# Attention over a click history: one input of the one-hot compare and of the row weighting in PSUM

## What was changed

The exponentials `e9` move from SBUF to columns of the PSUM tile that holds the scores. The counting row `iota` is copied once, by ScalarE, into columns of the PSUM tile `psM0` of the dense layer, and the compare reads that copy. Waits keep TensorE's writes and VectorE's reads of the same PSUM tile apart: TensorE waits for the pooled sum before it writes scores, and for the compare before it writes `psM0` for a group; VectorE waits until ScalarE has read the dense layer before it compares.

```diff
-        e9 = sb("e9", [P, SLOTS + 1])
...
+        e9 = psS[:, 32:32 + SLOTS + 1]
+        iota_ps = psM0[:, 2 * P:3 * P]
...
+            act.activation(iota_ps, iota, ACT.Copy)
             act.activation(bias_last[:, :], psM0[0:D, 0:1], ACT.Identity, bias=b0[0:D, :]).then_inc(bias_read, 1)
...
-                act.activation(e9[:, :], score9[:, :], ACT.Exp, bias=neg_max[:, :]).then_inc(weighted, 1)
+                act.activation(e9, score9[:, :], ACT.Exp, bias=neg_max[:, :]).then_inc(weighted, 1)
...
             def permute(g):
 
-                pe.wait_ge(pick_ready, g + 1)
                 pe.wait_ge(moved_ready, g + 1)
...
                 if kind == 0:
+                    pe.wait_ge(pick_ready, g + 1)
                     pe.matmul(psM0[:, 0:P], w_last[:, :], itemT[0:D, bass.ds(g * P, P)], start=True, stop=True
                               ).then_inc(last_l1, 1)
...
                 pe.wait_ge(scores_read, t + 1)
+                pe.wait_ge(pooled, t + 2)
...
-            dve.memset(e9[:, :], 1.0)
+            dve.memset(e9, 1.0)
...
                     pick[:, :, :], rank[:, :].rearrange("p (g o) -> p g o", o=1).broadcast_to([P, G1, P]),
-                    iota.rearrange("p (o q) -> p o q", o=1).broadcast_to([P, G1, P]), ALU.is_equal
+                    iota_ps.rearrange("p (o q) -> p o q", o=1).broadcast_to([P, G1, P]), ALU.is_equal
                     ).then_inc(pick_ready, 1)
 
+            dve.wait_ge(bias_read, 1)
             pick_group()
...
                                   rows_x[:, bass.ds(other, 1), :, :].rearrange("p o j f -> p (o j) f"),
-                                  e9[:, :].rearrange("p (j o) -> p j o", o=1).broadcast_to([P, SLOTS + 1, AW]),
+                                  e9.rearrange("p (j o) -> p j o", o=1).broadcast_to([P, SLOTS + 1, AW]),
                                   ALU.mult).then_inc(soft_step, 1)
...
                 dve.wait_ge(rank_step, g + 1)
+                dve.wait_ge(m0_ready, g * 2 + 2)
                 pick_group()
```

## The program it belongs to

```python
hist = hist_W[history_seq]                       # 2048 x 200 x 64
t = i_emb[:, None, :]
tb = jnp.broadcast_to(t, hist.shape)
feat = jnp.concatenate([hist, tb, hist * t, hist - t], axis=-1)
h = jax.nn.relu(feat @ aW0 + ab0)
h = jax.nn.relu(h @ aW1 + ab1)
scores = (h @ aW2 + ab2)[..., 0]
pad_mask = history_seq == 0
scores = jnp.where(pad_mask, jnp.float32(-1000000000.0), scores)
w = jax.nn.softmax(scores, axis=-1)
pooled = jnp.einsum('bl,bld->bd', w, hist)
x = jnp.concatenate([u_emb, i_emb, c_emb, d_emb, user_dense, item_dense, pooled], axis=-1)
h = jax.nn.relu(x @ mW0 + mb0)
h = jax.nn.relu(h @ mW1 + mb1)
logit = (h @ mW2 + mb2)[..., 0]
return jax.nn.sigmoid(logit)
```

## Baseline

| | |
|---|---|
| time, median of 3 runs (lowest to highest) | 1108.54 us (1106.11 to 1109.11) |
| the profiled execution's own time / its span | 1115.64 us / 1113.4 us |
| busy share: GpSimd / TensorE / VectorE / ScalarE | 73% / 70% / 61% / 37% |
| mean granted TensorE clock, share of full | 0.827 |
| chain that ended last: GpSimd's gathers / issue | 42% / 23% of the span |
| one-hot compare (`pick`) | 17 times, mean 2154 ns |
| row weighting (`prod`) | 108 times, mean 771 ns |

### Its profile

One profiled execution on the slowest core, in us unless ns is written; L12 is line 12 of the kernel. 1 busy time (PEld: TensorE's weight loads), 2 busy tenths in 40 slices (PEclk: granted clock), 3 DMA queues, 4 the chain that ended last, 5 costly groups with the idle time before them and its releaser, 6 DMA issues.

```text
span 1113.4 us, 16995 instructions
## 1 busy us (share of the span) xinstructions
PE 780.3 (70%) x3417; PEld 442.5 (40%) x3418; DVE 676.8 (61%) x2055; ACT 407.9 (37%) x909; POOL 809.2 (73%) x812
## 2 busy tenths in 40 slices
PE   3247886675765786678778767766677878767776
PEld 1124343353433444335344434434344544434443
DVE  7677766356564674756657574646666475756544
ACT  5214543333333343343434333333333333433333
POOL 6737777777777777777777777777777777777750
PEclk9668997779887878877887988778898777888877
DMA  4103411211111111111111111111111111111110
GB/s 136 26 11 25 25 26 24 26 28 24 26 25 25 26 25 26 25 27 26 24 27 26 26 25 26 24 26 26 24 27 24 26 25 26 24 26 24 25 23 0
DMA packets 42759, 30.37 MB, mean 27 GB/s; under 512 B 28848, under 2 KB 28992, under 8 KB 42752
## 3 DMA queue, kind: packets, MB, share of 16 engines
q0 software_dynamic: 25728, 26.40, 14.5%
q1 hardware_dynamic: 17024, 3.90, 1.6%
HBM read 29.79 MB, written 0.01 MB: 27 GB/s over the span
## 4 chain that ended last, share of the span: by engine, by line
POOL 42%; issue 23%; PE 5%; POOLq 4%; DVE 2%; ACT 1%; DMA 1%; DVEq 0%; ACTq 0%; SPq 0%
POOL hist_in L435 42%; POOLq L452 3%; DMA hist_in<-in_table,idx 1%; PE psL L668 1%; PE psL L740 1%; PE psT L656 1%; PE psL L673 1%; DVE hot L1115 0%; PE psL L747 0%; POOLq L457 0%; PE psS L769 0%; PE psV L723 0%; ACT h L544 0%; POOLq L450 0%; DVE prod L1049 0%
## 5 line engine op out<-in xcount | busy, mean ns | idle before, releaser
L435 POOL DMA_INDIRECT hist_in<-in_table,idx x804 | 801.9, 997 | 269.9 <-issue 241.6
L656 PE MATMUL psT<-cst,hist_pe 128*128 128x128 f32 x432 | 86.8, 334 | 168.3 <-ACT hist_pe L517 168.2
L668 PE MATMUL psL<-itemT,aw 128*128 (+1 forms) x216 | 161.6, 841 | 1.9 <-ACT itemT L528 1.2
L1040 DVE TENSOR_TENSOR pT<-psT,itemT 128x512 f32<-128x512 f32 x108 | 74.7, 692 | 139.4 <-ACT hT L559 125.1
L673 PE MATMUL psL<-hT,aw 128*128 128x512 f32 x216 | 150.9, 787 | 0.0
L1049 DVE TENSOR_TENSOR prod<-rows_x,e 128x585 f32<-128x585 f32 x108 | 83.3, 771 | 106.0 <-issue 56.3
L1054 DVE TENSOR_REDUCE rows_x<-prod 128x585 f32 x108 | 129.7, 1201 | 16.8 <-DVE prod L1049 12.2
L656 PEld LDWEIGHTS psT<-cst,hist_pe 128*128 128x128 f32 x432 | 54.9, 163 | 213.7 <-ACT hist_pe L517 194.2
L517 ACT ACTIVATE hist_pe<-hist_in 128x512 f32 (+1 forms) x108 | 67.6, 626 | 168.1 <-SPq L420 149.6
L740 PE MATMUL psL<-pT,aw 128*128 128x512 f32 x214 | 126.3, 675 | 4.0 <-DVE pT L1040 2.2
L747 PE MATMUL psL<-h,aw 128*64 128x256 f32 x428 | 73.6, 424 | 76.2 <-ACT h L544 76.2
(11 more groups left out here) (200 smaller groups left out, 1057.9 us busy)
## 6 DMA issues: line engine op xcount, KB each, us to landing
hist_in<-in_table,idx POOLq DMA_INDIRECT x804, 2.4
idx<-rows_all SPq DMA_DIRECT2D x108, 4.0 KB
hist_nat<-in_history SPq DMA_DIRECT2D x3, 500.0 KB, 6.0
mw<-in_mlp SPq DMA_DIRECT2D x1, 658.5 KB, 7.4
aw<-in_attention SPq DMA_DIRECT2D x1, 420.5 KB, 6.5
cst<-in_consts SPq DMA_DIRECT2D x1, 348.5 KB, 3.2
side_nat<-in_side SPq DMA_DIRECT2D x1, 272.0 KB, 6.7
hist_nat<-in_history SPq DMA_DIRECT2D x1, 100.0 KB, 2.5
```

The costliest lines, as they stand in the source:

```text
L435: pool.indirect_dma_start(out=hist_in[:, p, j, :], out_offset=None, in_=a["table"], in_offset=bass.IndirectOffsetOnAxis(ap=idx[p][:, j:j + ...
L656: ins = pe.transpose(psT[:, q * P:(q + 1) * P], hist_pe[:, q * P:(q + 1) * P], ident)
L668: pe.matmul(psL1[:, :].rearrange("p (q n) -> p q n", q=PAIRS), w_item, item, start=True, stop=False)
L1040: dve.tensor_tensor(pT[:, :].rearrange("p (q n) -> p q n", q=PAIRS), psT[:, :].rearrange("p (q n) -> p q n", q=PAIRS), item, ALU.mult).the ...
```

## Measured

The edit saved 3.3% of the run time.

The changed kernel takes 1071.2 us (median of 4 runs, 1070.36 to 1072.91), the kernel before 1108.61 (4 runs, 1106.11 to 1109.11). The ratio is 0.9669, 95% interval 0.9649 to 0.9689: 37.4 us, or 3.3%, faster.

The account below looks back on a forecast made before the run. GpSimd's 804 gathers were taken to bound the kernel. Compare 24 and weighting 26 us made 50, near the 46 of stretching; with perhaps 5 kept, about 40 us would come off: 1069 us, range 1060 to 1084.

Parts of the forecast that it names:

- the gathers bound the kernel, and the rest would keep up: GpSimd's 804 indirect gathers follow one another without waiting for data; ScalarE waits 149.6 us for rows, so the rest has room.
- a PSUM input releases the gathers: Gathers begun under VectorE operations with two SBUF inputs are stretched; one PSUM input for compare and weighting would end that.
- The compare's term: One-hot compare, one per group, longer than the gather pitch: always catches a gather, 16 x about 1.5 = 24 us.
- The weighting's term: Row weighting of 0.77 us: catches a gather in 0.77/1.24 of 108 cases, for 0.38 us on average, 26 us.
- small two-input operations: VectorE's masks, keys, user and item rows, left unchanged, were to keep perhaps 5 us of the gathers' stretching.
- The forecast of 40 us off the path: Gathers on GpSimd: about 40 us saved, some of it lost where the gathers' consumers become the limit.
- the total stretching of 46 us: All 804 gathers: mean 997 ns against 0.94 us undisturbed, 804 x 0.057 = 46 us.
- the terms' sum, 50: Stretching under compare, 24 us, and weighting, 26 us, added to 50, called near the 46 measured.
- the new waits would be met: Three waits added; the scores' wait for the pooled sum should be met, since VectorE sums before TensorE scores.

## Looking back

### Why the prediction was right

The prediction said 1069 us, faster; 1071.2 were measured. The main cause stands: while VectorE ran the compare or the weighting with both inputs in SBUF, a gather that GpSimd had just begun was held until about the end of the operation, and the gathers set the pace of the kernel. With one input of each in PSUM the 804 gathers went from 801.9 to 762.8 us busy, 39.1 us, and the time fell by 37.4.

Point by point:

- That the gathers bound the kernel, and the rest would keep up: right. Their idle time stayed (269.9 and 268.4 us) and ScalarE still waited 114.3 us for rows. With 782.1, 786.8, 787.3 and 800.7 us of gathers, kernels with part of the change, or with its waits alone, took 1091.30, 1096.67, 1092.40 and 1107.14 us: in every kernel the time is the gathers' busy time and 305 to 310 us more.
- That a PSUM input releases the gathers, read from one gather that began under a product with one PSUM input and took 0.94 us: right, and shown both ways. (In the trace of before 42 gathers began under that product, and none took over 0.95 us.) With all new waits kept and both operands put back in SBUF the kernel took 1107.14 us. With the compare's other input, the ranks, in PSUM instead of the counting row, no compare held a gather either. The Trainium skill, "SBUF — State Buffer", section "Who interferes with whom", says that a VectorE instruction with two SBUF inputs contends with a GpSimd instruction that reads SBUF, since its second input comes through a shared read interface, and that one with at most one SBUF input, outside its two-port modes, doesn't. A gather reads its indices (`idx`) in SBUF, and the traces agree: in the kernel before, compares with two SBUF inputs held 15 gathers for 24.7 us; in the kernels with one of its inputs in PSUM the compare held none. That this read is what is held isn't shown.
- The compare's term, 16 gathers of about 1.5 us, 24 us: right (15 gathers of 1.64 us, 24.7, in the trace of before).
- The weighting's term, 26 us: mis-sized, 14.9 measured. The step that failed is that a weighting of 0.77 us would catch a gather in 0.77/1.24 of its 108 cases (1.24 us is the gathers' pitch), for 0.38 us on average. That took the whole 0.77 us as the time in which a gather is held. In the trace of before, gathers that began 0.06 to 0.58 us after a weighting's start were held, and the time by which they were stretched plus that delay is always 0.64 or 0.65 us; those begun up to 0.03 us after the start, or 0.76 us and later, were not. So a weighting holds gathers begun in about 0.6 us of its time. As an estimate, 0.6/1.245 x 108 = 52 cases at 0.30 us on average make 16 us, against 49 cases and 14.9 us counted.
- That small two-input operations would keep perhaps 5 us: about right. 4.2 us of stretching stayed in all; 3.0 of it lies behind such operations, and 1.1 behind small ones with one tensor input, which the prediction didn't count.
- The forecast of 40 us off the path was taken from the total stretching of 46 us (43.4 when only gathers over 0.963 us are counted) less those 5, not from the two terms, so the weighting's error didn't reach it. That the terms' sum, 50, came out near 46 was luck: they measured 39.6 together, and with the 5 us of the small operations they would have made 55.
- That the new waits would be met: right. TensorE's score matmuls waited 2.1 us in all for the pooled sum, and the waits alone, with both operands back in SBUF, changed the time by 0.2% (ratio 0.9977, 0.9957 to 0.9998), to the faster side if anything.

### What to carry to other kernels

Where GpSimd's indirect DMAs set the pace, compare the mean of one with its least duration, and look at what VectorE was doing when the long ones began; count times least duration is the floor of their busy time. A two-input operation that holds them needs only one of its inputs moved to PSUM, and the smaller one serves (the 15 ranks did for the compare what the 128-wide counting row did). Expect the parts not to add up exactly: the compare's input alone gained 12.3 us, the weighting's alone 16.6, both 37.4, since an operation left as it was catches more or fewer gathers as its start falls against their pitch.

### What the runs showed of the hardware that was not expected

- It is a gather's beginning that counts. Each gather held by a compare or a weighting ended 0.80 to 0.83 us after that operation, while an undisturbed one takes 0.94 us in all. The other way round, a gather begun under the reduction that follows the weighting (one SBUF input, 1.20 us) took 0.94 or 0.95 us every time. What the gather does at its beginning isn't in the traces, nor whether it is held from its start or some 0.13 us later.
- The number of gathers that the same 108 weightings held, both inputs in SBUF, differed from kernel to kernel: 42, 49, 49 and 59, worth 12.1 to 20.9 us. In the kernel with only the compare's input in PSUM this alone left 6.0 us more stretching than had been expected.
- The hold also works the other way, but little. With both inputs in SBUF 19 weightings, in four traces, took 0.78 to 0.84 us instead of 0.77; each had a gather begun within 0.04 us of its own start, and that gather wasn't stretched. With one input in PSUM no weighting took over 0.768 us.
- Gathers were also stretched, a little, under small VectorE operations with one tensor input (`TENSOR_SCALAR`, 128x200 or 128x208). In the trace after, 15 gathers begun 0.03 to 0.09 us after the start of one took 0.03 to 0.10 us more, 0.9 us in all, as the second of the three gathers here:

```profile
606.05 0.94 POOL L436 DMA_INDIRECT hist_in<-in_table,idx  x1 [0.30 <-issue]
607.20 0.27 DVE L1084 TENSOR_SCALAR pen<-vals_all 128x208 f32 x1
607.29 0.99 POOL L436 DMA_INDIRECT hist_in<-in_table,idx  x1 [0.30 <-issue]
608.59 0.94 POOL L436 DMA_INDIRECT hist_in<-in_table,idx  x1 [0.30 <-issue]
```

No run here tries these operations by themselves.
